# Routed FFN: the last two blocks' results added by TensorE products instead of a scatter to memory, and rows gathered five blocks ahead instead of four

## What was changed

`AHEAD` becomes 5, the gathered rows' ring stays at three buffers. The last two blocks (`LATE = 2`, blocks 45 and 46) are no longer scattered. VectorE keeps their weighted results in SBUF as a high and a low part (`late_out`), and builds from the token table one matrix of ones and zeros per block (`own`, 128 slots by 1024 tokens, `late_tokens`), for which GpSimd writes the token numbers once (an iota). TensorE multiplies each 128 tokens' part of `own` with the two parts (`late_rows`, four products of 128x512 for each of the eight pieces), and VectorE adds that bank to the piece in a second addition. SP's read-back now waits for the scatters up to block 43 (odd) and 44 (even). The new tiles lie over the space of experts that no block uses any more by then (the wait for `w_split`).

```diff
-XRING, YRING, PAIRS, AHEAD, EARLY = 3, 3, 3, 4, 3
+XRING, YRING, PAIRS, AHEAD, EARLY = 3, 3, 3, 5, 3
+LATE = 2
+SPENT = (NB - LATE - 3) // NT
+LATE_BANKS = (0, 1, 4, 5)
...
+        with ExitStack() as in_store:
+            sb("first_spent", [P, 2, GU, H], at=in_store)
+            token_no = sb("token_no", [P, T], at=in_store)
+            own = sb("own", [P, LATE, T], F32R, in_store)
+            yh, yl = sb("yh", [P, LATE, H], F32R, in_store), sb("yl", [P, LATE, H], F32R, in_store)
+            late_token = sb("late_token", [P, LATE], at=in_store)
...
                 for i, to in ((1, other), (0, g.x)):
-                    sp.wait_ge(summed[i], 16 * len(range(i, NB, 2)))
+                    sp.wait_ge(summed[i], 16 * len(range(i, NB - LATE, 2)))
...
-                for b in range(NB):
+                for b in range(NB - LATE):
                     if b + AHEAD < NB:
                         tokens(b + AHEAD)
+                    if b == NB - LATE - 1:
+                        pool.wait_ge(w_split, 2 * (SPENT * NT + 1))
+                        pool.iota(token_no[:, :], [[1, T]], base=0, channel_multiplier=0,
+                                  allow_small_or_imprecise_dtypes=True).then_inc(numbered, 1)
                     pool.wait_ge(y_ready, b + 1)
...
+                def late_rows(t, i):
+                    out = g.bank(LATE_BANKS[t % 4])
+                    picked = own[:, i, t * P:(t + 1) * P]
+                    pe.matmul(out, picked, yh[:, i, :], start=i == 0, stop=False)
+                    return pe.matmul(out, picked, yl[:, i, :], start=False, stop=i == LATE - 1)
+
+                pe.wait_ge(own_ready, LATE)
+                pe.wait_ge(late_split, 1)
+                for t in range(4):
+                    late_rows(t, 0)
+                pe.wait_ge(late_split, LATE)
+                for t in range(NT):
+                    if t >= 4:
+                        pe.wait_ge(back, t - 3)
+                        late_rows(t, 0)
+                    late_rows(t, 1).then_inc(late_ready, 1)
...
+                def late_tokens():
+                    dve.wait_ge(numbered, 1)
+                    dve.tensor_copy(late_token[:, :], token[:, NB - LATE:NB]).then_inc(late_step, 1)
+                    dve.wait_ge(late_step, 1)
+                    for i in range(LATE):
+                        dve.tensor_scalar(own[:, i, :], token_no[:, :], late_token[:, i:i + 1], None, ALU.is_equal)\
+                            .then_inc(own_ready, 1)
+
+                def late_out(b):
+                    i = b - (NB - LATE)
+                    dve.wait_ge(down_ready, b + 1)
+                    dve.tensor_scalar(yh[:, i, :], g.bank(2 + b % 2), weight[:, b:b + 1], None, ALU.mult)\
+                        .then_inc(late_high, 1)
+                    dve.wait_ge(late_high, i + 1)
+                    dve.scalar_tensor_tensor(out=yl[:, i, :], in0=g.bank(2 + b % 2), scalar=weight[:, b:b + 1],
+                                             in1=yh[:, i, :].bitcast(F32), op0=ALU.mult, op1=ALU.subtract)\
+                        .then_inc(late_split, 1)
...
-                    if b >= 1:
+                    if 1 <= b <= NB - LATE:
                         block_out(b - 1)
+                    elif b > NB - LATE:
+                        late_out(b - 1)
+                    if b == NB - LATE:
+                        late_tokens()
...
-                block_out(NB - 1)
+                late_out(NB - 1)
                 for t in range(NT):
                     dve.wait_ge(back_loaded[t], 32)
-                    dve.tensor_tensor(g.x[:, t, :], other[:, t, :], g.x[:, t, :], ALU.add).then_inc(back, 1)
+                    dve.tensor_tensor(g.x[:, t, :], other[:, t, :], g.x[:, t, :], ALU.add).then_inc(doubled, 1)
+                    dve.wait_ge(doubled, t + 1)
+                    dve.wait_ge(late_ready, t + 1)
+                    dve.tensor_tensor(g.x[:, t, :], g.bank(LATE_BANKS[t % 4]), g.x[:, t, :], ALU.add).then_inc(back, 1)
```

More of the change, by code:

```diff
@@ L1788, in routed_ffn @@
         other = store[:, 0:2, :, :].rearrange("p e w f -> p (e w f)").rearrange("p (n h) -> p n h", n=NT)
+        numbered, late_step, own_ready = sem("numbered"), sem("late_step"), sem("own_ready")
+        late_high, late_split, late_ready, doubled = sem("late_high"), sem("late_split"), sem("late_ready"), sem("doubled")
         def pair(p):
```

## The computation

```python
scores = jax.nn.sigmoid(x @ gate_w.T) + bias
topk_w, topk_idx = jax.lax.top_k(scores, TOPK)          # 4 of 16 experts
topk_w = topk_w / (jnp.sum(topk_w, axis=-1, keepdims=True) + 1e-20)
cw = jnp.sum(jax.nn.one_hot(topk_idx, E) * topk_w[..., None], axis=1)
g = jnp.einsum('th,eih->eti', x, Wg)                     # H = 512, I = 256
u = jnp.einsum('th,eih->eti', x, Wu)
z = jax.nn.silu(g) * u
out = jnp.einsum('eti,ehi->th', z * cw.T[:, :, None], Wd)
out = out + jax.nn.silu(x @ Sg.T) * (x @ Su.T) @ Sd.T    # the shared expert
```

## The kernel as it stood

| | |
|---|---|
| median of three runs | 2701.8 us |
| profiled execution, its time | 2701.01 us |
| profiled execution, its span | 2699.3 us |
| PE, PEld (weight loads) busy | 2518.7 us (93%), 1749.3 us (65%) |
| DVE, ACT, POOL busy | 1919.5 us (71%), 1496.0 us (55%), 874.1 us (32%) |
| block pipeline of L1f, of L1g (slices of the page in which DMA is busy 6 to 8 tenths) | about 1684 to 1950 us, about 2410 to 2677 us |

### One profiled run, no edit

One profiled execution on the slowest core, in us unless ns is written; L12 is line 12 of the kernel. 1 busy time (PEld: TensorE's weight loads), 2 busy tenths in 40 slices (PEclk: granted clock), 3 DMA queues, 4 the chain that ended last, 5 costly groups with the idle time before them and its releaser, 6 DMA issues. The chain is left out here.

```text
span 2699.3 us, 42041 instructions
## 1 busy us (share of the span) xinstructions
PE 2518.7 (93%) x14382; PEld 1749.3 (65%) x14382; DVE 1919.5 (71%) x3640; ACT 1496.0 (55%) x2530; POOL 874.1 (32%) x818
## 2 busy tenths in 40 slices
PE   7899999989999999999999988899868999898996
PEld 5444446768888888888888875566544444465663
DVE  6888634568777777777777677677678887376775
ACT  4778822335555555555555542566447778325663
POOL 2100214255435343434435220355411001014553
PEclk9899999989999999999999998999988999899998
DMA  4000000010000000000000006888820000268888
GB/s 179 1 1 1 1 21 1 1 52 20 21 25 21 20 28 17 24 17 24 17 24 23 15 1 233 272 195 203 188 94 1 1 1 2 78 216 258 200 198 212
DMA packets 68719, 196.23 MB, mean 73 GB/s; under 512 B 8960, under 2 KB 9728, under 8 KB 63392
## 3 DMA queue, kind: packets, MB, share of 16 engines
q1 hardware_dynamic: 47456, 144.25, 15.9%
q0 software_dynamic: 21056, 49.30, 9.9%
HBM read 153.14 MB, written 40.37 MB: 72 GB/s over the span
## 5 line engine op out<-in xcount | busy, mean ns | idle before, releaser
L1510 ACT ACTIVATE L1a_ph<-single 128x512 fp32r<-128x512 f32 (+3 forms) x384 | 174.3, 489 | 182.0 <-PE single L1595 181.3
L1501 ACT ACTIVATE L1a_probs<-pair,L1a_least 128x128 f32<-128x128 f32 (+7 forms) x256 | 189.9, 744 | 73.4 <-DVE L1a_least L1646 72.3
L1652 DVE TENSOR_TENSOR L1a_pl<-single,L1a_ph 128x512 fp32r<-128x512 f32 (+3 forms) x384 | 199.5, 549 | 42.3 <-ACT L1a_ph L1510 41.7
L1668 DVE SCALAR_TENSOR_TENSOR x<-single,L1a_rinv,x 128x512 f32<-128x512 f32 x256 | 189.5, 745 | 56.1 <-PE single L1251 55.8
L1478 POOL TENSOR_TENSOR L1a_swapped<-L1a_swapped,L1a_sin 128x512 f32<-128x512 f32 x80 | 129.3, 1617 | 296.2 <-ACT L1a_swapped L1542 296.2
L1646 DVE TENSOR_REDUCE L1a_least<-pair 128x1 f32<-128x128 f32 (+7 forms) x256 | 190.7, 750 | 42.9 <-PE pair L1584 42.3
L538 ACT ACTIVATE L0a_probsT<-pair 128x896 f32<-128x896 f32 (+2 forms) x192 | 148.9, 811 | 55.9 <-PE pair L677 44.1
L538 ACT ACTIVATE L1b_probsT<-pair 128x896 f32<-128x896 f32 (+2 forms) x192 | 148.9, 811 | 54.9 <-PE pair L677 43.0
L837 DVE CUSTOM_DVE_ANT_0 single<-single,later 128x384 f32<-128x384 f32 (+1 forms) x256 | 155.4, 646 | 20.6 <-PE single L654 20.2
L1595 PE MATMUL single<-ident,L1a_probs 128*128 128x128 f32 x1152 | 169.0, 274 | 0.8 <-DVE L1a_pl L1652 0.4
L1249 PE MATMUL single<-L1a_xh,L1a_wh 128*128 128x512 f32 x384 | 159.2, 415 | 0.0
(11 more groups left out here) (545 smaller groups left out, 7061.2 us busy)
## 6 DMA issues: line engine op xcount, KB each, us to landing
L1f_wd<-in_L1f_w SPq DMA_DIRECT2D x48, 512.0 KB
L1g_wd<-in_L1f_w SPq DMA_DIRECT2D x48, 512.0 KB
L1a_raw<-in_L1a_w SPq DMA_DIRECT2D x80, 256.0 KB, 2.6
L1f_store<-in_L1f_w SPq DMA_DIRECT2D x16, 1024.0 KB, 9.0
L1g_store<-in_L1f_w SPq DMA_DIRECT2D x16, 1024.0 KB, 9.8
sum<-L0a_pad_row SPq DMA_DIRECT2D x2, 2304.0 KB, 17.2
sum<-x SPq DMA_DIRECT2D x16, 256.0 KB
x<-sum SPq DMA_DIRECT2D x16, 256.0 KB, 6.3
```

The costliest lines, as they stand in the source:

```text
L1501: act.activation(probs[:, u % 2, 0:n], g.pair[u % 2][:, 0:n], ACT.Exp, bias=least[:, u % 4:u % 4 + 1], scale=-1.0, accum_out=rsum[:, h % 2 ...
L1510: act.activation(p_tile(ph, u, i), turned_bank(u, i), ACT.Copy).then_inc(p_high, 1)
L1652: dve.tensor_tensor(p_tile(pl, u, i), turned_bank(u, i), p_tile(ph, u, i).bitcast(F32), ALU.subtract)\
L1668: dve.scalar_tensor_tensor(out=g.x[:, t, :], in0=aux_bank(("O", h, t)), scalar=rinv[:, h % 2, t:t + 1], in1=g.x[:, t, :], op0=ALU.mult, op ...
```

## Timing with the edit

Run time went down by 1.6%.

The changed kernel takes 2658.9 us (median of four runs, 2657.12 to 2659.78). The kernel before, on the same chip, takes 2702.73 us (four runs, 2691.83 to 2711.87). The ratio is 0.9839, with a 95% interval of 0.9802 to 0.9876. The forecast was 2674.5 us. The change won 43.8 us by the medians and 42.6 by the profiled executions, where I expected 26.5. The time lies inside the range of 2655 to 2692, near its fast end.

What follows compares the result with a forecast made beforehand. TensorE, busy 93% of the span, was taken as the bound, so only its waits and the idle ends could be won: 22 us from gathers plus 4.5 from the ends, 26.5 off 2701.0, gave 2674.5 us; range 2655 to 2692.

Steps and rivals of the forecast that it cites:

- the waits were not of the gathers' making: Block pipelines: TensorE waits for something else, so depth brings nothing; only the end's 4.5 us, 2696.5 us; chance 0.04.
- the DMA engines are the bound: Early stretches full, slack used once, 5.1 us per stage; late waits remain, read-back gains nothing net; 2691 us; chance 0.15.
- The DMA engines' work does not shrink: Early stretches, blocks 3 to 14: DMA work of 60.1 and 61.1 us as floor, allowing 10.6 + 9.1 us.
- the middle of the bounds: Early stretches of L1f and L1g: gain taken between two bounds, 7.9 and 7.1 us, together 15.
- the upper bound: Four stretches, blocks 3 to 46 of both stages: all 37 us over the 5.14 us pace won.
- both upper bounds: 37 us from the gathers and 12 us from the two ends, giving 2653 us; the range's fast end was 2655.
- the 22 and the 4.5: Expected gains: 22 us from deeper gathers in the four stretches, 4.5 us at the ends of L1f and L1g.
- the 6.75 us gap: L1f's early stretch: next block's transposes 6.75 us after a 2.33 us gather wait, granted clock 0.77.
- The end: Behind the last blocks: earlier read-back less 5.8 us of second additions per stage; 1.9 us won in L1f, 2.6 in L1g.
- the third rival: Read-back no earlier: odd sum's reading delays scatter 44, second additions paid in full, 11.7 us lost; chance 0.11.
- the slower rival: Read-back no earlier, 2713 us if gathers win nothing; costs from additions starting 13.9 us behind scatter 44; chance 0.11.
- What I counted at nothing: Ends of both stages: iota at most 4.3 us, comparisons with copy 2.2 us, low parts and products, hidden by idle time.

Runs made afterwards that it cites:

- ahead_only: The kernel before with gathers five blocks ahead instead of four and nothing else; 2665.35 us, ratio 0.9868 to the kernel before.
- late_only: The changed kernel with gathers put back to four blocks ahead; 2698.86 us, ratio 0.9974 to the kernel before.
- dense4: The kernel before, gathers four ahead, with the eight late 1 MB expert loads in consecutive blocks 0 to 7; 2687.28 us beside 2695.45.
- after: The changed kernel's own profiled execution, gathers five ahead and late products; 2658.37 us, median of four runs 2658.9 us.
- no_late: The kernel before without the scatters of blocks 45 and 46, their results left out of the output; 2683.8 us, ratio 0.9942.
- tuned: The changed kernel with every second first addition on GpSimd in L1f only and `late_tokens` called one block later; 2655.64 us, ratio 0.9838.
- again: The changed kernel itself, unaltered, timed once more for comparison; 2658.27 us, ratio 0.9853 to the kernel before.
- pool_adds: The changed kernel with the first addition of every second piece on GpSimd instead of VectorE; 2655.66 us, ratio 0.9833 to the kernel before.

## Review

### Why the prediction was right, and what was mis-sized

**The mechanism was right.** Gathers were what TensorE waited for: changing their depth alone removed all such waits but one of 0.2 us, and 35 us of time. The rival by which the waits were not of the gathers' making fell with ahead_only. The Trainium skill's figure that the prediction named for it ("DMA: Bandwidth & Descriptors", Anatomy of one DMA, 2.6 us by that estimate) is not what these gathers take: 3.6 us at the least, 5.1 in the median and 9.3 at the most. The rival "the DMA engines are the bound" wanted the late waits to stay and 5.1 us per stage from the early ones; they gave 13.8 and 13.5.

**The step that failed** is this one: "The DMA engines' work does not shrink. In the early stretches it fills 0.85 x 70.69 = 60.1 and 0.87 x 70.20 = 61.1 us; no order of issue makes these stretches shorter, unless work slips behind block 14." The stretches went to 56.86 and 56.72 us, below that floor, and the product went with them:

| kernel | share x length, L1f | GB/s x length |
|---|---|---|
| before | 0.85 x 70.69 = 60.1 us | 248 x 70.69 = 17.5 MB |
| late_only | 0.81 x 74.02 = 60.0 us | 234 x 74.02 = 17.3 MB |
| dense4 | 0.89 x 65.45 = 58.3 us | 263 x 65.45 = 17.2 MB |
| after, ahead_only | 0.97 x 56.86 = 55.2 us | 307 x 56.86 = 17.5 MB |

In L1g it went from 61.1 to 54.5 us, with 17.7 and 17.4 MB. The same bytes, within 2%, were moved in 5 to 7 us less of busy time, so nothing had slipped behind block 14, and the late stretches became shorter too. The busy share counts the time that packets are under way, and that is not a fixed amount of work. Why a packet is under way longer in the kernel before, the runs do not settle. From this floor came the second wrong choice, the middle of the bounds (15 us for the early stretches, 7 for the late). In its place stands the plain reading that I had as the upper bound: excess over the undisturbed pace of 5.14 us a block, all of it. It measured 27.3 us early and 9.2 us late. The sum with 37 instead of 22 would have been 2659.5, against 2658.4 in the profiled execution. The range held because its fast end was taken from both upper bounds; the 22 and the 4.5 were both too small.

**The clock** came back with the waits gone: the early stretches' granted clock went from 0.93 and 0.95 to 1.00. The prediction saw the 6.75 us gap and did not price it apart; dense4 and the changed kernel show its size, some 5 us of the 14.2 in L1f's early stretch.

**The end** was right in kind and mis-sized in several places, of which the first two nearly cancel. The even sum's reads went out 7.9 us behind scatter 44 (in L1g 7.5), not 6.0. Over the ten ends with the comparisons beside scatter 44 it is 6.4 to 8.7 us, and over the four of no_late and tuned, without them there, 6.4 to 7.7, so what sets it is open. The odd sum's 2 MB are read beside scatter 44, as the third rival had it. In the other direction, the first addition followed the reads' issue by 3.7 us (in L1g 4.6), not 5.9, which I put down to the x pieces no longer queueing behind the odd sum's. So it starts 11.55 and 12.15 us behind scatter 44, where 12.0 was forecast and 13.9 was the point at which the slower rival decides. The additions took 16.5 us in L1f, as forecast, and 10.7 in L1g (11.1). What the sum did not have at all is the tail of L1g, 3.5 us instead of 5.7 behind the last addition. The end gave 7.5 us in the profiled execution and 5.6 to 8.4 over the kernels with the same code there, where the sum had 4.5.

**What I counted at nothing** cost nothing on TensorE and VectorE. The iota took 1.58 us (I had at most 4.3), both comparisons 1.42 (2.2), within VectorE's idle time ahead of the next z. Their cover had a hole that the prediction missed: it looked at who waits for VectorE, not at who works beside it, and GpSimd's issue of scatter 44, which stands on the path that sets the end, was lengthened by 0.46 us. No effect on the end can be told from the scatter: the first addition starts 10.9 to 13.1 us behind scatter 44 with the comparisons beside it, and 11.2 to 12.9 without. The late products ran ahead of VectorE even where their clock was lowered. Two windows of the changed kernel's end of L1f:

```profile
1932.00:1937.00 5.00, 2.40 (x11) 1.51 (x9) 1.64 (x4) 0.00 (x0) 0.00 (x0) 1.00 1.05 393
1939.00:1944.00 5.00, 5.00 (x10) 3.12 (x11) 4.86 (x8) 0.00 (x0) 0.00 (x0) 0.50 0.05 20
```

The first is the read-back, with the DMA engines as full as in the earlier trace rows. In the second the granted clock is 0.50, the 1.2 GHz level, after TensorE had stood idle for 2.60 us of the first.

### What to carry to other kernels

Compare the slack of each prefetch, from issue to use, with the longest landing time and not the median: one block more of depth cost nothing here, where the buffer was already free, and it took away the waits, the clock lost behind them and nearly all of the spread between runs. Do not take the DMA engines' busy share times a stretch's length for work that cannot shrink; compare bytes and the best rate seen (393 GB/s in a burst here) instead. A second pass over data at the end of a program is worth pricing with what it hides behind: in L1g 5.4 us more of additions cost 2.2; in L1f, where no stores lay behind, 5.8 us more cost 7.0 with what goes with them.

### What the runs showed of the hardware that I had not expected

- GpSimd's issue of the scatter of block 44 takes 2.01 and 2.02 us when VectorE's comparisons of 128x1024 numbers run beside it (both stages of after, again and three more kernels), and 1.55 or 1.56 us when they do not (tuned, no_late and the kernels with the old end); the median over the 45 scatters of a stage is 1.59. The Trainium skill ("GPSIMD Engine Reference", Specifications) says that GpSimd shares its SBUF interfaces with VectorE and names 2-port modes and two SBUF inputs as what contends. The trace agrees in direction, and no run here separates these conditions.
- With both adding 128x512 numbers out of SBUF (pool_adds), GpSimd takes 1.27 to 1.82 us for one. VectorE takes 0.69 us alone; beside GpSimd it took 1.23 and 1.71 us in L1g for two additions and never over 0.69 in L1f. So half of the additions given away is not half of the time won.
- Single waits of TensorE of up to 3.25 us left the granted clock at 1.00 in dense4, where waits of 2.3 us or more in the kernel before were followed by a lowered one. In no_late the two stand side by side: behind a wait of 2.91 us the next 5 us were granted 0.66, behind one of 2.68 us the whole 1.00. The length of the wait alone does not decide it.
